# Second layer of a four-layer conditional network: 23 tiles of eight or four blocks instead of 38 of four

## What was changed

The second layer gets the first layer's kind of tiles: up to 16 of eight blocks and 7 of four, fixed in number. Six small tiles come first, then the sixteen wide ones, then the last small one. A wide tile is two units; a unit is one chunk of 128 hidden features, with two first products of 256 columns, one silu, one gate multiplication and one down product of 256 columns. A small tile stays one unit. The bank of combined weights is made per unit. The loops of the stage on TensorE, ScalarE and GpSimd are written out. The step numbers at which banks are made and copied are new: `w = u - (NH - 1) - 1` on TensorE and `w = u - (NH - 1) - 2` on VectorE, with NH = 7; both sides used the tile's number less 6 before. The tables of places are computed for both layers alike, by a few more small VectorE operations early in the kernel; that part is cut here.

```diff
-    NT = (B + E * (BT - 1)) // BT
+    NF1 = B // BK
+    N1 = NF1 + NH
+    NT = NF1 * BK // BT + NH
+    NE1 = NT + NT % 2
...
+    tiles_l1 = ([(NF1 + h, False) for h in range(NH - 1)] + [(f, True) for f in range(NF1)] + [(N1 - 1, False)])
+    units_l1 = [(n, c) for n, (_, full) in enumerate(tiles_l1) for c in range(C1 if full else 1)]
+    last_unit = [max(u for u, (k, _) in enumerate(units_l1) if k == n) for n in range(N1)]
+
+    def first_block(tile):
+        return tile * BK if tile < NF1 else NF1 * BK + (tile - NF1) * BT
...
-        def tile_cols_l1(eng, tile):
-            return load_regs(eng, cols_of[0:1, bass.ds(tile * BT + QK, BT)], (NB - 1) * S)
+        def blocks_l1(eng, first, n):
+            return load_regs(eng, cols_of[0:1, QK + first:QK + first + n], (NB - 1) * S)
...
-            def gather_l1(t, cols):
-                for m in range(BT):
-                    copy = nc.gpsimd.tensor_copy(x2_tiles[:, bass.ds(t * TC + m * S, S)], x1[:, bass.ds(cols[m], S)])
+            def gather_l1(n, cols):
+                tile, full = tiles_l1[n]
+                for m in range(BK if full else BT):
+                    copy = nc.gpsimd.tensor_copy(x2_tiles[:, bass.ts(first_block(tile) + m, S)], x1[:, bass.ds(cols[m], S)])
                 copy.then_inc(x_filled, 1)
 
 
-            cols = tile_cols_l1(pool, 1)
+            cols = blocks_l1(pool, first_block(tiles_l1[1][0]), BT)
             pool.wait_ge(tile_out, T_L1)
             gather_l1(1, cols)
-            with pool.Fori(1, NT // 2) as i:
-                for j in range(2):
-                    gather_l1(2 * i + j, tile_cols_l1(pool, 2 * i + j))
+            for n in range(2, N1):
+                tile, full = tiles_l1[n]
+                gather_l1(n, blocks_l1(pool, first_block(tile), BK if full else BT))
...
-            def silu(t, q):
-                act.wait_ge(gu_done, t + (U_L1 + 1))
+            def silu(u):
+                n, c = units_l1[u]
+                act.wait_ge(gu_done, u + (U_L1 + 1))
+                if tiles_l1[n][1]:
+                    nc.scalar.activation(act_buf[:, u % 4, :], ps[:, G_BANK + u % 4, 0:UNIT], ACT.Silu,
+                                         bias=slot_l1[n % 4][:, L1_B + c:L1_B + c + 1]).then_inc(act_done, 1)
+                    return
                 for c in range(C1):
-                    ins = nc.scalar.activation(act_buf[:, q, bass.ts(c, TC)], ps[:, G_BANK + q, bass.ts(c, TC)],
-                                               ACT.Silu, bias=slot_l1[q][:, L1_B + c:L1_B + c + 1])
+                    ins = nc.scalar.activation(act_buf[:, u % 4, bass.ts(c, TC)], ps[:, G_BANK + u % 4, bass.ts(c, TC)],
+                                               ACT.Silu, bias=slot_l1[n % 4][:, L1_B + c:L1_B + c + 1])
                 ins.then_inc(act_done, 1)
 
-            def four_l1(t, fills=4):
-
-                experts = tile_experts(act, t + (NS + 2), fills)
-                for j in range(4):
-                    silu(t + j, (2 + j) % 4)
-                    if j >= fills:
-                        act.wait_ge(wbot_done, WB_N - 3 + j)
-                        nc.scalar.activation(wbot[:, :, 4 * (WB_N - 4 + j):4 * (WB_N - 3 + j)],
-                                             ps[:, M_BANK + j % 2, :].rearrange("p (o i) -> p i o", o=4),
-                                             ACT.Copy).then_inc(last_wbot_copied, 1)
-                    if j < fills:
-                        act.wait_ge(dn_done, t + (U_L1 - 1 + j))
-                        fill_l1(j, experts[j])
+            def copy_last_wbot(w):
+                act.wait_ge(wbot_done, w + 1)
+                nc.scalar.activation(wbot[:, :, 4 * w:4 * w + 4], ps[:, M_BANK + w % 2, :].rearrange("p (o i) -> p i o", o=4),
+                                     ACT.Copy).then_inc(last_wbot_copied, 1)
...
-            with act.Fori(0, (NT - 2) // 4 - 1) as i:
-                four_l1(4 * i + 2)
-            four_l1(NT - 4, fills=2)
+            for u in range(len(units_l1)):
+                n = units_l1[u][0]
+                fills = u == last_unit[n] and 2 <= n < N1 - 2
+                if fills:
+                    expert, = tile_experts(act, NS + tiles_l1[n + 2][0], 1)
+                silu(u)
+                if fills:
+                    act.wait_ge(dn_done, U_L1 + last_unit[n - 2] + 1)
+                    fill_l1((n + 2) % 4, expert)
+                if u >= len(units_l1) - 2:
+                    copy_last_wbot(WB_N - len(units_l1) + u)
...
-            def hidden_l1(t, q):
-
-                dve.wait_ge(act_done, t + (U_L1 + 1))
+            def hidden_l1(u):
+
+                n, c = units_l1[u]
+                dve.wait_ge(act_done, u + (U_L1 + 1))
+                b = L1_B + C1
+                if tiles_l1[n][1]:
+                    V.scalar_tensor_tensor(hid_buf[:, u % 4, :], ps[:, G_BANK + u % 4, UNIT:2 * UNIT],
+                                           slot_l1[n % 4][:, b + c:b + c + 1], act_buf[:, u % 4, :],
+                                           ALU.add, ALU.mult).then_inc(hid_ready, 1)
+                    return
                 for c in range(C1):
-                    b = L1_B + C1 + c
                     ins = V.scalar_tensor_tensor(
-                        hid_buf[:, q, bass.ts(c, TC)], ps[:, G_BANK + q, UNIT + c * TC:UNIT + (c + 1) * TC],
-                        slot_l1[q][:, b:b + 1], act_buf[:, q, bass.ts(c, TC)], ALU.add, ALU.mult)
+                        hid_buf[:, u % 4, bass.ts(c, TC)], ps[:, G_BANK + u % 4, UNIT + c * TC:UNIT + (c + 1) * TC],
+                        slot_l1[n % 4][:, b + c:b + c + 1], act_buf[:, u % 4, bass.ts(c, TC)], ALU.add, ALU.mult)
                 ins.then_inc(hid_ready, 1)
 
-            def out_l1(t, q, expert):
-                dve.wait_ge(dn_done, t + (U_L1 + 1))
-                x_t = x2_tiles[:, bass.ds(t * TC, TC)]
-                V.scalar_tensor_tensor(x_t, ps[:, Y_BANK + q % 2, 0:TC], l1_w[:, bass.ds(expert, 1), L1_S:L1_W], x_t,
+            def out_l1(n, expert):
+                tile, full = tiles_l1[n]
+                dve.wait_ge(dn_done, U_L1 + last_unit[n] + 1)
+                cols = BK * S if full else TC
+                x_t = x2_tiles[:, first_block(tile) * S:first_block(tile) * S + cols]
+                V.scalar_tensor_tensor(x_t, ps[:, Y_BANK + n % 2, 0:cols], l1_w[:, bass.ds(expert, 1), L1_S:L1_W], x_t,
                                        ALU.add, ALU.add).then_inc(tile_out, 1)
 
-            def copy_wbot(n, j):
-
-                dve.wait_ge(wbot_done, n + 1)
-                V.tensor_copy(wbot[:, :, bass.ds(4 * n, 4)],
-                              ps[:, M_BANK + j % 2, :].rearrange("p (o i) -> p i o", o=4)).then_inc(wbot_free, 1)
-
-            def four_l1(t, n=None):
-
-                experts = tile_experts(dve, t + (NS - 2), 4)
-                for j in range(4):
-                    out_l1(t + (j - 2), j, experts[j])
-                    hidden_l1(t + j, (2 + j) % 4)
-                    if n is not None and n + j < WB_N - 2:
-                        copy_wbot(n + j, j)
-
-            for t in range(2):
-                hidden_l1(t, t)
+            def copy_wbot(w):
+
+                dve.wait_ge(wbot_done, w + 1)
+                V.tensor_copy(wbot[:, :, 4 * w:4 * w + 4],
+                              ps[:, M_BANK + w % 2, :].rearrange("p (o i) -> p i o", o=4)).then_inc(wbot_free, 1)
+
             cols = []
-            for t in range(2, NT, 4):
-                four_l1(t, t - WB_0 if t >= WB_0 else None)
-                if len(cols) < len(X2_DVE):
+            experts_out = {}
+            for u, (n, c) in enumerate(units_l1):
+                if u >= 2 and last_unit[units_l1[u - 2][0]] == u - 2:
+                    out_l1(units_l1[u - 2][0], experts_out[units_l1[u - 2][0]])
+                hidden_l1(u)
+                w = u - (NH - 1) - 2
+                if 0 <= w < WB_N - 2:
+                    copy_wbot(w)
+                if u == last_unit[n]:
+                    experts_out[n], = tile_experts(dve, NS + tiles_l1[n][0], 1)
+                if u >= 8 and len(cols) < len(X2_DVE):
                     cols.append(block_cols(dve, X2_DVE[len(cols)] * BT))
-                elif t == NT - 8:
-                    experts_last = tile_experts(dve, NS + NT - 2, 2)
-            for t in range(NT - 2, NT):
-                out_l1(t, t % 4, experts_last[t - (NT - 2)])
+            for n in (N1 - 2, N1 - 1):
+                out_l1(n, experts_out[n])
...
-            def wbot_bank(n, j):
+            def wbot_bank(w):
+                pe.wait_ge(wbot_free, w + 1)
                 for k in range(4):
-                    mm = T.matmul(ps[:, M_BANK + j % 2, bass.ts(k, B)], masked[0:KP, bass.ds(4 * n + k, 1), :], y_stack[:],
+                    mm = T.matmul(ps[:, M_BANK + w % 2, bass.ts(k, B)], masked[0:KP, 4 * w + k, :], y_stack[:],
                                   start=True, stop=True)
                 mm.then_inc(wbot_done, 1)
 
-            def down_l1(t, q):
```

(187 more changed lines are left out.)

## The computation

```python
x = x + L0(x, cond)  # 2 of 8 gelu experts per block (128->512->128), plus a shared one
x = x + L1(x, cond)
x = x + L2(x, cond)
x = x + L3(x, cond)  # base product plus low-rank products weighed by cond

def L1(x, onehot, W_up, b_up, W_gate, b_gate, W_down, b_down):   # the second layer
    expert = argmax(onehot, -1)                                  # one of 8 experts per block
    up = einsum('bsd,bhd->bsh', x, W_up[expert]) + b_up[expert]  # 128 -> 256
    gate = einsum('bsd,bhd->bsh', x, W_gate[expert]) + b_gate[expert]
    return einsum('bsh,bdh->bsd', silu(up) * gate, W_down[expert]) + b_down[expert]

def L2(x, y, weight, mask, bias):                                # the third layer
    w = einsum('bg,got->bot', y, weight * mask)                  # the combined weights of a block
    return einsum('bnt,bot->bno', x, w) + bias
```

## Baseline

| | before |
|---|---|
| median of 3 runs | 342.25 us (342.02 to 343.12) |
| profiled execution: its own time | 342.01 us |
| its span | 340.3 us |
| TensorE busy | 333.7 us (98%) |
| VectorE busy | 272.2 us (80%) |
| ScalarE busy | 246.3 us (72%) |
| GpSimd busy | 201.1 us (59%) |
| granted TensorE clock | 1.00 |

### One profiled run, no edit

How to read it: one execution, slowest core, us unless ns; L and a number is a source line. 1 busy time by engine, 2 the same in 40 slices (tenths; PEclk the granted TensorE clock), 3 DMA queues, 4 the chain that set the end, 5 groups by cost and what they waited for, 6 DMA issues and landing times.

```text
span 340.3 us, 10143 instructions
## 1 busy us (share of the span) xinstructions
PE 333.7 (98%) x2490; PEld 302.6 (89%) x2490; DVE 272.2 (80%) x788; ACT 246.3 (72%) x569; POOL 201.1 (59%) x567
## 2 busy tenths in 40 slices
PE   7999999999999999999999999999999999999996
PEld 5788887789999999999999999999999999987774
DVE  5858969996878898888889988888569989975564
ACT  5666655676687777787777778776788888876773
POOL 6565646886456777777777777773265553007620
PEclk9999999999999999999999999999999999999999
DMA  7999000040000000000000000002730000000113
GB/s 252 442 412 432 10 0 3 0 99 0 0 5 2 0 0 0 0 0 0 0 0 0 0 0 0 0 0 60 161 65 0 0 3 0 0 0 4 64 65 123
DMA packets 7219, 18.71 MB, mean 55 GB/s; under 512 B 3850, under 2 KB 4234, under 8 KB 6666
## 3 DMA queue, kind: packets, MB, share of 16 engines
q1 hardware_dynamic: 6908, 18.05, 15.2%
q10 hardware_dynamic: 288, 0.39, 0.4%
HBM read 15.52 MB, written 2.92 MB: 54 GB/s over the span
## 4 chain that ended last, share of the span: by engine, by line
PE 93%; DVE 1%; issue 0%; ACT 0%; DVEq 0%
PE ps L1350 16%; PE ps L1297 11%; PE ps L1340 9%; PE ps L1341 9%; PE ps L1342 9%; PE ps L1304 5%; PE ps L1227 4%; PE ps L1228 4%; PE ps L1229 4%; PE ps L1320 4%; PE ps L1258 2%; PE ps L1392 2%; PE ps L1449 2%; PE ps L1252 2%; PE ps L1253 2%; PE ps L1331 2%
## 5 line engine op out<-in xcount | busy, mean ns | idle before, releaser
L1350 PE MATMUL ps<-hid_buf,slot_down 128*128 128x256 f32 x256 | 75.9, 379 | 0.0
L1000 DVE TENSOR_TENSOR hid_buf<-ps,act_buf 128x256 f32<-128x256 f32 x142 | 56.4, 414 | 24.1 <-ACT act_buf L603 23.8
L603 ACT ACTIVATE act_buf<-ps 128x256 f32<-128x256 f32 x142 | 50.7, 378 | 13.8 <-PE ps L1320 6.1
L1340 PE MATMUL ps<-x_hi,shared_hi 128*128 128x256 f32 x128 | 47.9, 374 | 0.0
L1340 PE MATMUL ps<-x_hi,slot_hi 128*128 128x256 f32 x128 | 47.5, 371 | 0.0
L1022 DVE SCALAR_TENSOR_TENSOR x<-ps,w_skill,x 128x32 f32 x256 | 45.6, 238 | 0.3 <-PE ps L1350 0.3
L437 POOL COPY slot_x<-arena 128x32 f32 x196 | 45.2, 278 | 0.0
L1297 PE MATMUL ps<-late,slots 128*128 (+1 forms) x304 | 41.7, 281 | 0.1
L447 POOL TENSOR_TENSOR x_lo<-slot_x,x_hi 128x256 fp32r<-128x256 f32 x32 | 23.8, 745 | 30.0 <-ACT x_hi L584 30.0
L1350 PEld LDWEIGHTS ps<-hid_buf,slot_down 128*128 128x128 f32 x256 | 39.6, 190 | 0.4 <-DVE hid_buf L1000 0.3
L498 POOL COPY late<-x (+1 forms) x148 | 24.4, 209 | 26.0 <-issue 17.0
(11 more groups left out here) (226 smaller groups left out, 891.2 us busy)
## 6 DMA issues: line engine op xcount, KB each, us to landing
skill_gu<-in_skill_gate_up_dram SPq DMA_DIRECT2D x1, 4096.0 KB, 15.8
l_w<-in_l_dram SPq DMA_DIRECT2D x1, 3092.0 KB, 28.1
skill_gu<-masked_weight SPq DMA_DIRECT2D x6, 384.0 KB
arena<-in_x_dram SPq DMA_DIRECT2D x8, 256.0 KB, 5.0
arena<-in_skill_down_dram SPq DMA_DIRECT2D x1, 2048.0 KB, 21.0
out_dram<-l_w SPq DMA_DIRECT2D x7, 256.0 KB, 2.1
masked_weight<-arena SPq DMA_DIRECT2D x1, 768.0 KB, 5.1
arena<-in_l_dram SPq DMA_DIRECT2D x1, 576.0 KB, 6.6
```

Source lines behind the costliest of these rows:

```text
L603: nc.scalar.activation(act_buf[:, q, :], ps[:, G_BANK + q, 0:UNIT], ACT.Gelu_apprx_tanh).then_inc(act_done, 1)
L1000: V.tensor_tensor(hid_buf[:, q, :], ps[:, G_BANK + q, UNIT:2 * UNIT], act_buf[:, q, :], ALU.mult).then_inc(hid_ready, 1)
L1340: T.matmul(y, slot_hi[j][:, w], slot_x_hi[j], start=True, stop=False)
L1350: T.matmul(ps[:, Y_BANK + 1 - j, 0:KC], slot_dn[j][:, bass.ts(c, D)], hid_buf[:, c, :], start=c == 0, stop=c == C0 - 1).then_inc(dn_done, 1)
```

## Forecast, written ahead of the run

The prediction took the second layer to last as long as TensorE's own stream plus its waits. Throughput -0.8 us and late bank copies +5.8 us summed to +5.0 us, giving 347.2 us, range 342.8 to 349.5.

## Measured

New time over old: 1.0119, so slower.

| | before | after |
|---|---|---|
| median, same comparison | 342.69 us (342.02 to 343.36, 4 runs) | 346.97 us (346.24 to 347.13, 4 runs) |
| span of the profiled execution | 340.3 us | 344.8 us |
| its own time | 342.01 us | 346.87 us |
| TensorE busy | 333.7 us | 335.5 us |
| VectorE busy | 272.2 us | 267.5 us |

The ratio is 1.0119, with a 95% interval of 1.0098 to 1.0139: 4.3 us slower, though VectorE and ScalarE have less to do.

What follows compares the result with a forecast made beforehand.

Steps and rivals of the forecast that it cites:

- throughput alone: Second layer on TensorE, waits left out: sixteen wide tiles against one extra small tile, time falls about 0.8 us.
- a wide tile's stream: TensorE, second layer: two wide half-units take 3.06 us, against 3.21 for two small tiles; sixteen save about 2.4 us.
- the extra small tile: TensorE, second layer: 39 units replace 38 tiles, which gives back 1.6 us.
- the wait: TensorE at the bank in every second step: restart after 2.32 us against arrival after 1.96, 0.36 us lost per wide tile.
- the stream of a unit: TensorE, one wide half-unit: first products 0.88, down product 0.43, bank 0.22, together 1.53 us.
- The step that decided: Second layer: VectorE's bank copy stands behind the tile's output, which awaits the down product; 5.8 us lost over sixteen wide tiles.
- slack on ScalarE and VectorE: Second layer: half the weight fills on ScalarE and fewer small VectorE operations give slack that nothing uses; no gain.
- The end: End of the second layer's stage: ScalarE's last two copies and the reordering after it keep their shape; no size given.
- The strongest counter-case: Second layer: wide output and hidden product overlap more, the bank copy comes in time, 341.4 us; no chance of its own.

## Afterwards

### Why the prediction was right, and where its sizes were off

The change made the kernel slower, 346.97 us against 342.69, because VectorE now frees the banks of combined weights too late for TensorE. TensorE makes bank w one step before VectorE's copy of it, and with two banks it needs the copy of bank w-2, which VectorE makes in the step just before. In every second step that copy stands behind the tile's output, and the output waits for a down product. From the start of the down product to the bank's restart pass 2.29 us; TensorE is there after 2.01 and loses 0.28 us. Fifteen banks came late in the profile, 4.6 us in all. With the copy alone put back into the bank's own step the kernel took 342.31 us, and with the copy one step late but moved ahead of the output 341.80 us: either edit takes the whole loss away, with the wide tiles and their code as they are. With the copy one tile late in the kernel before, TensorE's loops written out, and no wide tile in it, the time was 347.09 us. So the loss needs no wide tile.

The forecast was 347.2 us, 5.0 above its base of 342.25; measured were 346.97 us and, in the same comparison, 4.3 above 342.69. So the forecast time lies closer to the measured one than the forecast difference does, since the kernel before came out 0.4 us higher in the comparison: that is luck.

Point by point:

- That throughput alone would bring little was right. The prediction had a wide tile's stream at 3.06 us and a net of -0.8 us, with sixteen wide tiles saving 2.4 us and the extra small tile giving back 1.6. It set two small tiles at 3.21 us, though its own 1.62 per tile makes 3.24 and a saving of 2.9. Without the wait a wide tile measured 3.16 us, so the saving was 1.3 us: the stream of a unit was mis-sized, 1.58 us and not 1.53, above all its first products, 0.92 us from start to start and not 0.88. The extra tile was mis-sized too: the banks stay 32, so there is one more tile without a bank, and such a tile took 1.34 us in the kernel before (246.42 to 247.76). With the copy in its own step the wide tiles and the last small one took 51.75 us, against 51.89 for the 32 small tiles. The Trainium skill, in "TensorE: Matmul & The Clock Gate", section "Back-to-back issue gap", says that in a stream of weight loads and products both together set the spacing, and that the gap of an isolated product is too short for few columns and too long for many. Here a 256-column record lasts 0.38 us and starts 0.22 to 0.23 us ahead of the next; no run tells the parts of the two operations apart.
- The step that decided was right in its mechanism: the copy behind the output, reached in every second step. Its length was said to be 2.32 us and was 2.29, with the restart 0.06 us after the copy and not 0.10. That the wider output, hidden product and copy would take the 1.46 us of the narrow ones was assumed without a reason; they took 1.47 because two differences cancelled, 0.40 instead of 0.26 us from the output to the hidden product and 0.39 instead of 0.52 from there to the copy. That is luck too. The wait was said to be 0.36 us per wide tile and was 0.28, because TensorE arrives later (2.01 and not 1.96 after the down product). The prediction took sixteen such waits, 5.8 us; fifteen came, 4.6 us. The sum of stream and wait, which is what counts, was said to be 3.42 us per wide tile and was 3.44.
- That slack on ScalarE and VectorE brings nothing was nearly right. In the wide stretch ScalarE's busy time fell from 43.4 to 27.2 us and VectorE's from 45.8 to 39.1, and the stretch grew by 2.7. The six small tiles ahead of it did become 0.28 us shorter, but not by that slack: there TensorE waited 0.23 us for a gather by GpSimd in the kernel before, and again 0.24 with only TensorE's loops written out, and no such wait is left in the changed kernel. GpSimd's gathers took about 1.0 to 1.3 us a tile in their loop; written out, twenty copies, five tiles, took 3.84. The prediction had no term for this.
- The end was said to keep its shape, which was nearly right. The last bank too was late, and the small tile with it took 1.86 us; with the copy in its own step it took 1.61. From there to the third layer 0.42 us were saved, and 0.57 in the rest. These two were not pursued.
- The strongest counter-case, 341.4 us if the copy came in time, did not come about in the change; the two edits that make it come in time measured 342.31 and 341.80.

One part is open: how much of the measured 4.3 us lies ahead of the second layer. The changed kernel's profile reached that layer 1.19 us later than the profile of before, and in its first 7 us the shared up weights landed later: ScalarE waited 0.87 us for them and began on them at 6.68 us and not 5.82. The kernel before with only TensorE's loops written out reached it 1.21 us late as well, in an execution of 343.15 us where its median is 342.10; in it TensorE's 512-column records stood 0.43 us apart from 6.6 to 8.3 us, against 0.23 in the kernel before at 7.2 to 7.7, both at a granted clock of 1.00. The kernel before alone spread from 341.99 to 343.61 us over nineteen executions. So such a start says little of a kernel, and part of the 4.3 us may lie in it. The second layer itself does not depend on it. From its first product to the third layer's the kernel before took 62.63 us, the changed one 66.51, and with the copy back in its own step or ahead of the output 62.05 and 62.04: the late copies cost 4.5 us there.

### What to carry to other kernels

When two engines pass buffers round, write down for each step which copy the maker waits for and everything that stands ahead of that copy on its engine, waits included; then compare the length of that path with the maker's arrival. An index shifted by one step used up a whole step of lead, and neither engine's busy share shows it. Put the operation that frees a buffer ahead of one that waits for later work, or give it its step of lead back; reckon the repaired kernel before keeping a wider tile, since here it was worth less than 1 us.

### What the runs showed that was not expected

A short wait on TensorE costs several times its length when the code behind it computes its operands in a loop. In the kernel with four-block tiles and the copy one tile late, the form with TensorE's loops took 357.34 us and the written-out form 347.09 us, while without the late copy the two forms took the same time, 342.21 and 342.10 us. After a bank 0.19 us late the looped form needed 0.74 us from the bank's start to the next product, the written-out form 0.23. Where the late bank was the last in the loop's body of four tiles, 1.08 to 1.15 us passed. Nor was the loss confined to the late bank: after the first one, at 256.25 us, the next six banks started on time behind their down products, yet each was followed by its next product after 0.33 to 0.94 us, where 0.22 is usual. Writing the loops out takes away both the computing of operands and the loop's turn, and no run separates them; inside the body, where nothing turns, 0.71 to 0.76 us were left. The likely reason, not shown, is that the engine's instruction stream runs ahead of the products and loses that lead at a wait; the traces show the delay, not the reason. The Trainium skill, in "Advanced Engine Details and Errata", section "Sequencer Loop", describes engine instructions that are pushed into a queue and wait there for their semaphores, and control instructions that run in the sequencer's own code. Both forms' times, 357.34 and 347.09 us, fit this, but no run here shows the queue.
